# The scaling of the retention heads and the addition of the shared expert's product change places on VectorE

### What is the reference?

```python
qk = einsum(qr, kr) * mask
qk = qk / clip(abs(qk.sum(-1)), 1.0)
out = einsum(qk, vr)                          # (token, head, 32)
out = (out - mean) / sqrt(var + 1e-5)         # for each head
x = x + (silu(x_n @ Wg + bg) * out) @ Wo + bo
xf = layernorm(x)
scores = softmax(xf @ gate_w.T)               # route: 4 groups, keep 2, take 2 experts
z = silu(xf @ ws1 + bs1) * (xf @ ws3 + bs3) @ ws2 + bs2     # shared expert
x = x + routed_experts(xf) + z
```

### What does the change do?

On VectorE, the call of `take_shared` (a copy of 16 logits, an addition of 256 columns of PSUM bank 2 to the stream, and in one slot of eight the counts of the routing) moves from ahead of the instruction that writes `normed` to behind it. Both stay behind the rotation and ahead of the update of the state. Waits and operands are the same, and no other engine's program changes.

```diff
                     dve.tensor_tensor(qk_rot[:, :], qk_rot[:, :], qk_cos[:, :], ALU.add).then_inc(q["rot_ready"], 1)
-                if before:
-                    take_shared(t - 1, u - 2, route, route is not None and u == COUNTS_AT % B)
                 if tail:
                     dve.wait_ge(q["gn_pow_ready"], t + 1)
                     if some(t):
                         dve.wait_ge(q["nT_ready"], t)
                     dve.tensor_tensor(normed[:, :].rearrange("p (g n d) -> p g n d", g=4, n=4),
                                       so_bank[:, :, O_AT:O_AT + 4 * VW].rearrange("p g (n w) -> p g n w", w=VW)[:, :, :, 0:VD],
                                       gn_pow[:, :].rearrange("p (g n) -> p g n", g=4).unsqueeze(3)
                                       .broadcast_to([P, 4, 4, VD]), ALU.mult).then_inc(q["normed_ready"], 1)
+                if before:
+                    take_shared(t - 1, u - 2, route, route is not None and u == COUNTS_AT % B)
```

### Where does the old version spend its time?

One profiled execution on the slowest core, in us unless ns is written; L12 is line 12 of the kernel. 1 busy time (PEld: TensorE's weight loads), 2 busy tenths in 40 slices (PEclk: granted clock), 3 DMA queues, 4 the chain that ended last, 5 costly groups with the idle time before them and its releaser, 6 DMA issues.

```text
span 1343.7 us, 47494 instructions
## 1 busy us (share of the span) xinstructions
PE 1200.2 (89%) x17760; PEld 1020.9 (76%) x17760; DVE 944.3 (70%) x2818; ACT 578.3 (43%) x1764; POOL 578.6 (43%) x552
## 2 busy tenths in 40 slices
PE   1899999999999999999999999999978888999990
PEld 1688878787788778877887778777867777899880
DVE  4576677877877787787778787887855543447876
ACT  1333343334334333433433343334327677888760
POOL 0223323344445444543444344434434776555560
PEclk9899999999999999999999999999989999999995
DMA  8500013322223211111111112211144777759969
GB/s 211 194 14 14 26 10 73 85 68 73 65 66 96 65 42 58 53 49 42 57 53 50 57 58 68 74 49 46 54 122 132 206 203 205 187 175 299 342 225 316
DMA packets 157698, 143.78 MB, mean 107 GB/s; under 512 B 47955, under 2 KB 146334, under 8 KB 157470
## 3 DMA queue, kind: packets, MB, share of 16 engines
q1 hardware_dynamic: 143649, 102.92, 27.5%
q0 software_dynamic: 13824, 37.83, 7.6%
HBM read 77.59 MB, written 63.04 MB: 105 GB/s over the span
## 4 chain that ended last, share of the span: by engine, by line
PE 69%; DVE 12%; issue 7%; DMA 4%; SPq 4%; POOL 2%; ACT 1%; DVEq 0%; ACTq 0%; POOLq 0%
PE bank L500 13%; PE bank L596 9%; PE bank L559 9%; PE bank L589 8%; PE so_bank L650 5%; PE bank L606 5%; PE so_bank L704 4%; DVE normed L986 3%; DVE gated L1007 3%; PE bank L547 3%; PE bank L713 3%; PE bank L704 2%; DMA tile_x<-slot_rows 2%; PE so_bank L641 2%; PE bank L604 2%
## 5 line engine op out<-in xcount | busy, mean ns | idle before, releaser
L1319 POOL TENSOR_TENSOR rstd<-var_eps,half_neg 128x1 f32<-128x1 f32 x128 | 77.9, 609 | 514.2 <-DVE var_eps L891 514.2
L1341 POOL TENSOR_TENSOR gn_pow<-gn,half_neg 128x16 f32<-128x16 f32 x64 | 186.7, 2918 | 72.2 <-DVE gn L1038 72.2
L1378 POOL DMA_INDIRECT y_rows<-tile_y,tile_dest x160 | 157.1, 982 | 109.3 <-DVE tile_dest L1258 58.3
L778 ACT ACTIVATE squares<-so_bank 128x528 f32<-128x528 f32 x64 | 39.1, 612 | 271.4 <-PE so_bank L650 271.4
L596 PE MATMUL bank<-xnT,wg 128*128 128x128 f32 x1024 | 143.1, 283 | 0.0
L1350 POOL DMA_INDIRECT slot_rows<-stage,slot_i x128 | 127.5, 996 | 33.6 <-issue 31.4
L559 PE MATMUL bank<-wo,gated 128*64 128x256 f32 x1024 | 126.4, 388 | 16.6 <-DVE gated L1007 16.5
L589 PE MATMUL bank<-xn2T,ws 128*128 128x128 f32 x1024 | 131.3, 282 | 0.5 <-ACT xn2T L784 0.5
L596 PEld LDWEIGHTS bank<-xnT,wg 128*128 128x128 f32 x1024 | 125.5, 193 | 2.7
L500 PE MATMUL bank<-wqk,xnT_r 128*128 128x512 f32 x384 | 107.9, 414 | 17.4 <-DVE base L940 13.2
L589 PEld LDWEIGHTS bank<-xn2T,ws 128*128 128x128 f32 x1024 | 120.8, 194 | 1.1 <-ACT xn2T L784 1.1
(11 more groups left out here) (175 smaller groups left out, 2609.0 us busy)
## 6 DMA issues: line engine op xcount, KB each, us to landing
tile_x<-slot_rows SPq DMA_DIRECT2D x160, 128.5 KB
stage<-xn_rows SPq DMA_DIRECT2D x64, 256.0 KB
picked<-y_rows SPq DMA_DIRECT2D x32, 512.0 KB, 5.5
stream<-in_L_attn_x_dram SPq DMA_DIRECT2D x8, 1024.0 KB, 5.3
xn_rows<-xn SPq DMA_DIRECT2D x64, 128.0 KB, 1.7
out_dram<-stream SPq DMA_DIRECT2D x16, 512.0 KB
w<-in_L_ffn_We_dram SPq DMA_DIRECT2D x40, 128.0 KB, 3.0
tab<-table_rotary_dram SPq DMA_DIRECT2D x8, 512.0 KB, 4.5
```

What stands on the lines that cost most here:

```text
L1319: pool.tensor_tensor(rstd[:, w:w + 1], var_eps[:, w:w + 1], half_neg[:, 0:1], ALU.pow).then_inc(ready, 1)
L1341: pool.tensor_tensor(gn_pow[:, :], gn[:, 2, :], half_neg[:, :], ALU.pow)\
L1378: pool.indirect_dma_start(out=y_rows, out_offset=bass.IndirectOffsetOnAxis(ap=tile_dest[:, t % 12:t % 12 + 1], axis=0), in_=tile_y[t % 4][ ...
```

### How fast was the old version?

| | before |
|---|---|
| median of 3 runs (lowest to highest) | 1347.49 us (1346.18 to 1348.75) |
| the profiled execution's own time | 1345.91 us |
| its span in the profile | 1343.7 us |
| TensorE busy | 1200.2 us (89%) |
| VectorE busy | 944.3 us (70%) |
| ScalarE busy | 578.3 us (43%) |
| GpSimd busy | 578.6 us (43%) |
| chain that ended last: TensorE, VectorE | 69%, 12% of the span |
| of it at `normed` (L986), at `gated` (L1007) | 3%, 3% |

### Did it help?

Change in run time: -1.7%.

The changed kernel took 1325.57 us (median of 4 runs, 1322.65 to 1326.69) against 1348.12 us of the kernel before beside it (1346.18 to 1349.72): ratio 0.983, 95% interval 0.9809 to 0.9851, so 22.6 us less. The profiled execution of the changed kernel took 1326.69 us, with a span of 1324.5 us.

What follows compares the result with a forecast made beforehand. TensorE was taken to bound the first stage, stopping ahead of the transposes of `normed`; 63 x 0.46 = 29.0 us (at most 32.1), less a tenth, gave 26 us and 1321.5 us, between 1315 and 1333 us.

Steps and rivals of the forecast that it cites:

- The main cause: VectorE, behind the rotation: `normed` (0.68 us) fills 0.61 us of idle time, so TensorE's stop ahead of its transposes goes.
- the copy and addition start 0.07 us later: VectorE, behind `normed`: logits' copy and addition start about 0.07 us later, end near 618.6, ahead of TensorE's 618.89.
- 0.46 us: TensorE, ahead of the transposes of `normed`: the stop in the slot shown, claimed to go in 63 slots, 29.0 us.
- a tenth off: Whole first stage: a tenth deducted for what lands later in the slot, giving 26 us.
- VectorE's update of the state: VectorE: update starts when the keys and values are done and may hold `gated` back by some hundredths, an estimate.
- the wait of the output projection for `gated`: TensorE, ahead of the output projection: the wait for `gated`, 16.5 us in all, was claimed to stay.
- something that could catch part of the gain: ScalarE's split of the queries ahead of the scores, unmoved by the change, might catch part of the gain; no size.
- The term that was mis-sized: First stage's total gain: 26 us forecast, after a tenth taken off for what lands later in the slot.
- The sum: First stage: 63 x 0.46 = 29.0 us, at most 32.1 us by the total wait; less a tenth, 26 us.

### Why was the prediction right, and in which step it was off?

Forecast were 1321.5 us (1315 to 1333), 26 us less; measured were 1325.57 us, 22.6 us less.

**The main cause, as forecast.** In the kernel before, VectorE stood idle 0.61 us in a slot of 14.8 us, behind the rotation, waiting for the shared expert's product. Only after that came the copy and addition of this product, and then the 0.68 us of `normed`, for which TensorE waited 32.1 us in all. With `normed` ahead, its 0.68 us fill the idle time: that wait of TensorE is gone and the median slot falls from 14.84 to 14.43 us. That it is the filled idle time and not the order was shown by keeping the new order and making `normed` wait for the shared product: 1343.31 us, where the kernel before took 1346.50 us on the same chip, and a slot of 14.79 us. TensorE needs both results ahead of its transposes, `normed` and bank 2 given back by the addition, so an exchange of the two on VectorE is worth nearly nothing where both still stand behind the same wait.

**The addition isn't delayed.** The forecast let the copy and addition start 0.07 us later. In the trace `normed` ends at 593.63 us, 0.02 us after the shared product, and the copy starts at 593.65 us. It loses nothing.

**Of 0.46 us, 0.41 us became gain.** In the slot shown, TensorE's stop ahead of the transposes of `normed` was 0.46 us. The forecast took a tenth off it for what lands later in the slot, and named VectorE's update of the state, which now starts only when the keys and values are done. That size was right. VectorE waits 0.41 us ahead of the update, then runs it and `gated` back to back, so `gated` starts at 595.16 us, 0.13 us behind the end of the transposes (594.37 + 0.66 = 595.03); in the slot before the change it started 0.04 us behind it. That this delay is what takes the 0.05 us is read from one slot and was not tested. Over 63 slots 0.41 us make 25.8 us.

**A wait that didn't stay.** The forecast kept the wait of the output projection for `gated`, 16.5 us in all. It fell to 0.9 us, and a wait of the scores for ScalarE's split of the queries came instead, 13.6 us. The forecast had named the split only as something that could catch part of the gain. It costs nothing, though: with one of its two copies left out the wait for the split vanished, the wait for `gated` came back with 21.8 us, and the median slot stayed at 14.43 us. `gated` ends at 595.84 us and the scores at 595.95 us, so near to each other that taking the one away only brings up the other.

**The term that was mis-sized: 26 us of gain were 22.6 us.** The sum held for each slot, but the forecast took every slot as a like one, with nothing new in between. In the first trace of the changed kernel three slots of 63 are 1.1 to 3.1 us longer than before. TensorE stands there 1.22 to 1.76 us in the midst of its own matmuls, with no releaser, and the span fell by 19.2 us only (1343.7 to 1324.5). Behind two of the three stops the granted clock fell as well: over the 3.0 us behind the longest it was 0.50 (1.2 of 2.4 GHz), and 12 matmuls of the gate's projection took 2.93 us there, where a second trace of the same kernel has 1.61 us at 1.00. Each of the three stops ended 1.38 to 1.46 us after a packet of an instruction queue had landed, and this packet had begun 4.8 to 5.5 us into the slot, where in the kernel before it began after 2.8 to 3.0 us. In the second trace two of the three stops are missing and the span is 1317.5 us, 26.2 us below the 1343.7 us of before; that run took 1319.66 us, 26.8 us less than the kernel before beside it (1346.50 us). So the forecast's 26 us are about what the reordering gives when most of the stops stay away. That these stops are the whole of the 3.4 us that are missing in the median is likely from these two traces, but not shown, since the other runs that the median is taken from have no trace.

### What carries over to other kernels?

Where an engine that runs in order waits for another one's result, look for work of its own further down whose inputs are already there and which a bottleneck engine waits for: moved into the wait, it is free, here 0.68 us of work in 0.61 us of idle time. Check that what is pushed back is not needed earlier by the same consumer: here both results were needed, and the exchange paid only because the first could not begin yet. A wait that comes up afterwards with 13.6 us need not be worth removing, if another chain ends within about a tenth of a microsecond of it.

### What did the runs show of the hardware?

TensorE can stop in the midst of a row of small matmuls for a reason that no semaphore shows. The stops that cost a slot 1 us or more were 1.1 to 1.8 us long and lay in or right behind the 64 small matmuls of the scores with the values (L650), which run in 1.13 us. They came in the two traces of the changed kernel and in the one that was built with 64 empty instructions ahead. They didn't come in the kernel before (one of 0.84 us apart), nor with the wait put back, nor with the split made shorter, although the order of TensorE's matmuls is the same in all of them. In the kernels nearly free of them TensorE also waits for `gated` ahead of the output projection, in those with them it waits ahead of the scores instead.

They go along with late packets of an instruction queue. The page lists 145 packets with 2.38 MB on queue 8 in both traces, about two in a slot. In slots 21, 37 and 53 (counted from 1, from one start of the transposes of `qk_rot` to the next) the first packet began 4.8 to 5.5 us after the slot's start in the five cases with such a stop: after 5.5, 4.9 and 4.8 us in the first trace of the changed kernel, after 4.9 us in slot 21 of the second, and after 5.2 us in slot 21 of the one built with the empty instructions. In the other 13 cases of the six traces it began after 2.3 to 3.6 us (3.0, 2.9 and 2.8 in the kernel before). The Trainium skill, in "Runtime: NRT & Kernel Launch", section "Instruction fetch mechanics", says that an engine's instructions are fetched in blocks of 16 KiB by its sequencer over a DMA queue of its own while the current block runs, and that the cost of a block's border is mostly hidden. The size agrees with the page's 145 packets (2.38 MB / 145 = 16.4 KB), and in most slots nothing is seen of it; in the slots named here it was not hidden.

The traces tie the stop to the packet. The first stage has 14 stops of 0.3 us or more without a releaser, in four of the six traces. In each of them TensorE went on 1.24 to 1.58 us after a packet of queue 8 had landed. And each lies at one distance in its program: the number of TensorE's recorded instructions (weight loads, matmuls and those of its sequencer) that started before the matmul behind the stop is 194 more than a multiple of 256 all 14 times, as 10178, 18114 and 26050 in slots 21, 37 and 53 of the first trace. (In the kernel built with 64 empty instructions, of which its trace has no record, it is 194 too; had they been fetched with the program, it would be 64 less.) The count of packets goes with that: 145 x 256 = 37120, and TensorE has 37186 recorded instructions. At none of these places, in any of the six traces, did it go on sooner than 1.22 us after the packet for it had landed. So TensorE stood there for the next piece of its own program. A late packet alone doesn't bring a stop: in slot 23 of the first trace it began after 5.0 us and landed after 6.2 us, but the next such place was at 8.2 us, 2.0 us behind the landing, and the slot has 14.42 us.

What makes the packet late is not shown. In the three traces in which TensorE waits for `gated` ahead of the output projection it was late in none of these slots (nine cases), in the three in which it waits for ScalarE's split instead, in five of nine. That this wait gave the packet its time, so that the reordering itself brings the stops, is possible, but was not tested.
